# Causal mask of two attention layers: an addition by VectorE in PSUM in place of a product on TensorE

### What is the reference?

```python
# layer 0
logits = jnp.einsum('bthd,bThd->bhtT', q, k) * jax.lax.rsqrt(jnp.float32(HEAD_SIZE))
mask = (i >= j).astype(logits.dtype)
logits = logits - 10000000000.0 * (1.0 - mask)
weights = jax.nn.softmax(logits, axis=-1)
attn = jnp.einsum('bhtT,bThd->bthd', weights, v)
...
# layer 1
def attn_map(qi, ki):
    s = jnp.einsum('bqhd,bkhd->bhqk', qi, ki) * scale
    s = jnp.where(causal, s, neg)
    return jax.nn.softmax(s, axis=-1)
p = p1 - lam * p2
o = jnp.einsum('bhqk,bkhe->bqhe', p, v)
```

### What does the change do?

In both layers the score product of each step ends its accumulation by itself and signals; the mask product is gone. VectorE adds the same tile onto the diagonal block in PSUM, waits for its own addition, and then takes the row maximum. One semaphore is added in each layer. To have enough of them, GpSimd clears those of layer 0 at the start of the attention of layer 1.

```diff
--- before.py
+++ after.py
@@ -51,6 +51,7 @@
         self.nc = nc
         self.ctx = ctx
         self.taken = {}
+        self.finished = []
         sb, ps = self.sb, self.psum
         self.ps = ps("acc", [P, 8, BANK], F32)
         self.x = sb("x", [P, TILES, D], F32)
@@ -307,6 +308,8 @@
             mod.products(pe)
             for i in range(TILES):
                 norm.turn(pe, i, banks)
+
+        core.finished.append(s_const)
 
 
 def causal_blocks(i):
@@ -374,6 +377,7 @@
         projected = core.sem("projected", ctx)
         kept = core.sem("kept", ctx)
         scored = core.sem("scored", ctx)
+        masked = core.sem("masked", ctx)
         maxed = core.sem("maxed", ctx)
         exped = core.sem("exped", ctx)
         inverted = core.sem("inverted", ctx)
@@ -449,9 +453,8 @@
                 n = causal_blocks(i) * P
                 for c in range(0, n, BANK):
                     e = min(n, c + BANK)
-                    pe.matmul(S[s % 2][:, c:e], qt[b][:, i * P:i * P + P], kt[b][:, c:e], start=True, stop=(e < n))
-                pe.matmul(S[s % 2][:, n - P:n], core.ident_bf[:], core.causal_bf[:], start=False,
-                          stop=True).then_inc(scored, 1)
+                    last = pe.matmul(S[s % 2][:, c:e], qt[b][:, i * P:i * P + P], kt[b][:, c:e], start=True, stop=True)
+                last.then_inc(scored, 1)
 
             def transposes(p, s):
                 i = s % TILES
@@ -626,6 +629,9 @@
             def maxes(p, s):
                 n = causal_blocks(s % TILES) * P
                 dve.wait_ge(scored, STEPS * p + s + 1)
+                dve.tensor_tensor(S[s % 2][:, n - P:n], S[s % 2][:, n - P:n], core.causal_bf[:],
+                                  ALU.add).then_inc(masked, 1)
+                dve.wait_ge(masked, STEPS * p + s + 1)
                 dve.tensor_reduce(nmax[:, s % 2:s % 2 + 1], S[s % 2][:, 0:n], AX_X, ALU.max,
                                   negate=True).then_inc(maxed, 1)
 
@@ -677,6 +683,8 @@
             pair(PAIRS - 1, True)
             add_gated(dve, core, 0, bo, wo_loaded, 32, gated, bo_gated, [S[i % 2][:, 0:D] for i in range(TILES)],
                       outed, added, norm)
+        core.finished += [projected, kept, scored, maxed, exped, inverted, normed, turned, turned_kept, valued,
+                          att_kept, outed, added, bo_gated, rounded, rest_done, wo_loaded, bias_loaded, masked, *w_sem]
 
 
 def add_gated(dve, core, which, b, b_loaded, loaded, gated, gated_done, outs, outed, added, norm):
@@ -1384,9 +1393,8 @@
                 n = causal_blocks(i) * P
                 for c in range(0, n, BANK):
                     e = min(n, c + BANK)
-                    pe.matmul(S[m][:, c:e], q[b][m][:, i * P:i * P + P], k[m][:, c:e], start=True, stop=(e < n))
-                pe.matmul(S[m][:, n - P:n], core.ident_bf[:], core.causal_bf[:], start=False,
-                          stop=True).then_inc(scored, 1)
+                    last = pe.matmul(S[m][:, c:e], q[b][m][:, i * P:i * P + P], k[m][:, c:e], start=True, stop=True)
+                last.then_inc(scored, 1)
 
             def turn(g, t):
                 pe.wait_ge(mixed_done, STEPS * g + t + 1 + CREDIT)
@@ -1562,7 +1570,9 @@
 
         @block.gpsimd
         def _(pool):
-
+            for finished in core.finished:
+                pool.sem_clear(finished)
+            core.finished.clear()
             pool.wait_ge(lam_loaded, 32)
             pool.wait_ge(wo_loaded, 32)
             for h in range(2 * GROUPS * KT):
@@ -1631,6 +1641,9 @@
                 n = causal_blocks(s % TILES) * P
                 for m in range(MAPS):
                     dve.wait_ge(scored, MICRO * g + MAPS * s + m + 1)
+                    dve.tensor_tensor(S[m][:, n - P:n], S[m][:, n - P:n], core.causal_bf[:],
+                                      ALU.add).then_inc(masked, 1)
+                    dve.wait_ge(masked, MICRO * g + MAPS * s + m + 1)
                     dve.tensor_reduce(nmax[:, s % 2, m:m + 1], S[m][:, 0:n], AX_X, ALU.max,
                                       negate=True).then_inc(maxed, 1)
```

### What does the profiler show before the change?

One profiled execution on the slowest core, in us unless ns is written; L12 is line 12 of the kernel. 1 busy time (PEld: TensorE's weight loads), 2 busy tenths in 40 slices (PEclk: granted clock), 3 DMA queues, 4 the chain that ended last, 5 costly groups with the idle time before them and its releaser, 6 DMA issues. The chain is left out here.

```text
span 1775.1 us, 23877 instructions
## 1 busy us (share of the span) xinstructions
PE 1525.9 (86%) x8010; PEld 1166.6 (66%) x8010; DVE 1055.3 (59%) x2266; ACT 520.2 (29%) x1188; POOL 221.8 (12%) x341
## 2 busy tenths in 40 slices
PE   6999999999999739059999999999898999898126
PEld 4888888888877528026777777768764666686014
DVE  3666666666652701348868687873443677643694
ACT  3333333333311102024444444440212222322401
POOL 1000000000001241631111111120000000000110
PEclk9999999999999857569999999999898999899657
DMA  4000000000000317110000000002102000000000
GB/s 172 10 18 9 18 9 18 9 18 9 1 20 26 139 52 256 43 64 8 27 1 21 6 21 0 1 1 90 54 0 80 1 0 0 13 1 24 0 0 24
DMA packets 17189, 56.03 MB, mean 32 GB/s; under 512 B 3946, under 2 KB 7866, under 8 KB 15968
## 3 DMA queue, kind: packets, MB, share of 16 engines
q1 hardware_dynamic: 10976, 47.96, 7.8%
q0 software_dynamic: 3840, 5.14, 0.9%
q10 hardware_dynamic: 2304, 2.10, 0.4%
HBM read 51.10 MB, written 9.44 MB: 34 GB/s over the span
## 5 line engine op out<-in xcount | busy, mean ns | idle before, releaser
L552 ACT ACTIVATE arena<-acc,nmax 128x128 f32<-128x128 f32 (+7 forms) x128 | 94.9, 741 | 280.0 <-DVE nmax L629 260.0
L474 PE MATMUL acc<-arena,v 128*128 128x128 f32 x1152 | 149.2, 275 | 0.0
L629 DVE TENSOR_REDUCE nmax<-acc 128x1 f32<-128x128 f32 (+7 forms) x128 | 96.8, 756 | 85.7 <-PE acc L453 84.1
L474 PEld LDWEIGHTS acc<-arena,v 128*128 128x128 f32 x1152 | 143.1, 192 | 5.0 <-issue 0.2
L452 PE MATMUL acc<-kt,arena 128*128 128x512 f32 (+3 forms) x384 | 145.2, 487 | 0.0
L1417 PE MATMUL acc<-v,xn 128*128 128x256 f32 x576 | 134.8, 379 | 0.3 <-ACT o L1522 0.3
L179 ACT ACTIVATE ht<-acc,modc 128x128 f32<-128x128 f32 x128 | 49.6, 455 | 273.9 <-PE acc L169 273.5
L1515 ACT ACTIVATE arena<-acc,nmax 128x256 f32<-128x256 f32 (+7 forms) x128 | 94.4, 739 | 108.0 <-DVE nmax L1634 107.5
L1417 PEld LDWEIGHTS acc<-v,xn 128*128 128x128 f32 x576 | 108.1, 190 | 15.8 <-ACT o L1522 0.5
L1387 PE MATMUL acc<-k,wmod 128*128 128x512 f32 (+3 forms) x288 | 107.7, 495 | 4.8 <-ACT arena L1515 2.9
L1634 DVE TENSOR_REDUCE nmax<-acc 128x1 f32<-128x256 f32 (+7 forms) x128 | 94.7, 754 | 28.2 <-PE acc L1388 21.5
(11 more groups left out here) (335 smaller groups left out, 2974.6 us busy)
## 6 DMA issues: line engine op xcount, KB each, us to landing
wexp<-in_l_wexp SPq DMA_DIRECT2D x16, 768.0 KB, 6.1
wmod<-in_wmod SPq DMA_DIRECT2D x4, 1536.0 KB, 7.4
early<-in_l_wqkv SPq DMA_DIRECT2D x14, 385.0 KB, 3.0
wo<-in_l_wo SPq DMA_DIRECT2D x2, 2048.0 KB, 8.3
arena<-in_arena SPq DMA_DIRECT2D x1, 3072.0 KB, 12.0
arena<-in_arena SPq DMA_DIRECT2D x1, 2310.0 KB, 8.4
slots_in<-zero SPq DMA_DIRECT2D x4, 512.0 KB, 12.7
rows<-slots_in ACTq DMA_DIRECT2D x16, 128.0 KB, 2.1
```

The source lines that it names most:

```text
L474: last = pe.matmul(V[:, (i % 4) * P:(i % 4) * P + P], v[b][:, j, :], probs_t[:, s % 2, j, :], start=(j == 0), stop=(j == causal_blocks(i) ...
L552: act.activation(probs[:, s % 2, 0:n], S[s % 2][:, 0:n], ACT.Exp, bias=nmax[:, s % 2:s % 2 + 1], accum_out=rsum[:, s % 2:s % 2 + 1]).then_ ...
L629: dve.tensor_reduce(nmax[:, s % 2:s % 2 + 1], S[s % 2][:, 0:n], AX_X, ALU.max, negate=True).then_inc(maxed, 1)
```

### How fast was the old version?

| | |
|---|---|
| time, median of 3 runs | 1775.97 us (1775.49 to 1776.97) |
| span of the profiled execution | 1775.1 us |
| TensorE products, busy | 1525.9 us (86%) |
| VectorE, busy | 1055.3 us (59%) |
| ScalarE, busy | 520.2 us (29%) |
| GpSimd, busy | 221.8 us (12%) |
| stretch 45 to 540 us (mostly attention of layer 0): TensorE, VectorE busy | 491.14, 322.60 of 495 us |
| stretch 1030 to 1130 us (inside attention of layer 1): TensorE, VectorE busy | 99.37, 78.70 of 100 us |
| stretch 1130 to 1186 us (end of attention of layer 1): TensorE, VectorE busy | 55.38, 46.96 of 56 us |

### Faster or slower?

The edit cost 0.77% of the run time.

The kernel after took 1789.76 us (1786.01 to 1789.94, 4 runs) against 1775.73 us before, taken beside it: a ratio of 1.0077, with a 95% interval of 1.0061 to 1.0093. It is slower, by about 14 us: clear of the interval, and less than 1%. The profiled execution of after has a span of 1788.2 us, 13.1 longer than before.

What follows compares the result with a forecast made beforehand. TensorE was taken to set the pace in most steps of both layers. Layer 0 at +3 us and layer 1 at -1.5 summed to +1.5 us, giving 1777 us, between 1770 and 1784.

Steps and rivals of the forecast that it cites:

- What the product gives back: Both layers: 128 mask products in each, holding TensorE about 0.055 us apiece, return at most 7 us a layer.
- The mechanism in layer 0: Layer 0: in 3 of a pair's 16 steps the transposes wait for the normalising; with small slack, +0.2 us a pair.
- what such a step costs: Layer 0, steps waiting for the normalising: 0.33 us added, less 0.055 for earlier scores, so 0.28 us longer each.
- the last pair: Layer 0, last pair of heads: no projection groups in its second half, so another +1.3 us.
- Layer 1 "has slack of 1 us or more in most steps": Layer 1: most steps have a projection group and this slack, so they give 0.11 us each, 7 us in all.
- the opening: Layer 1, first three steps: scores wait for the exponentials, which takes back 1.5 us.
- the last eight: Layer 1, last eight steps: VectorE works without pause, two additions of 0.33 us lengthen about six steps, +4 us.
- The strongest way to the other side: Layer 0's slack absorbs the addition, both layers give most of 14 us, about 1766 us; chance of faster 0.23.

### Why was the prediction wrong?

The prediction was 1777 us, within 0.2% of before, from a sum of +3 us for layer 0 and -1.5 for layer 1. Measured were +6.5 and +6.9, and 1789.76 us.

**The main cause.** At a step at which TensorE waits for VectorE, the addition makes the wait 0.33 us longer; the product that it replaces had held TensorE for 0.05 us. In total the removed products gave back 12 us (a kernel with no mask at all was 5.6 us shorter than before in layer 0 and 6.2 in layer 1), and the additions cost 25 (against that kernel, 12.1 in layer 0 and 13.1 in layer 1). The difference is the 13.4 us by which the two layers grew; the profiled executions differ by 13.1.

**What the product gives back: right.** 7 us a layer were forecast from two starts 0.05 us apart. The usual distances behind all products, summed, fell by 6.5 us in layer 0 and 7.1 in layer 1, though each mask product is recorded with 0.22 us. The Trainium skill (Perfetto Trace Analysis, section Identifying the Most-Contended Engine) says that the busy share of matmuls is not a good measure of how close a kernel is to roofline, since they are pipelined. The traces agree: in the stretch of before that is mostly attention of layer 0, TensorE was recorded busy for 491 of 495 us, and the distances between its starts still held 14.8 us of waits.

**The mechanism in layer 0: right; its size: too small.** It was forecast that three steps of each pair of heads wait for the normalising, and they are those that do. Before, two of the three had waits of 0.24 and 0.19 us and the third had none; after, the three have 0.63, 0.58 and 0.40. One term that was mis-sized is what such a step costs: 0.28 us was forecast, 0.33 measured. The sum subtracted 0.055 because the scores end earlier without their product, but the transposes ahead in TensorE's queue start earlier by the same amount, so the distance from one transposition to the next grows by the whole addition. A second term was left out: in seven places, one in each pair but the last, the projection group waits for VectorE's copy of the group before it, 2.5 us in the waits of after and none before. A pair of heads therefore took 60.0 us instead of 59.2, 0.8 more and not 0.2. For the last pair, which has no projection groups in its second half, 1.3 us more were forecast, and its second half grew by 1.2.

**The place in VectorE's queue costs, and not the load: shown for layer 0.** With 36 us of the same additions put where VectorE waits for the exponential, and the product kept, layer 0 was 0.8 us longer than before, counted from its first transposes. The change in layer 0 alone made it 6.8 us longer.

**Layer 1 "has slack of 1 us or more in most steps": the step that failed.** From it the prediction took that the 7 us of the products remain, but for 1.5 us in the opening (the first three steps) and 4 in the last eight. The last eight were about right: the waits there grew by 3.2. The opening grew by 3.0, and how much of that is the additions' is open: with the change in layer 0 alone it was 1.6 us longer too, at a granted clock of 0.50 (1.2 GHz) from 807.3 to 813.9 us. What was missed lies between the two, 8 us where nothing was forecast:

- VectorE runs the first three groups of layer 1 as a loop, and at each of its two returns it idles about 2.7 us with work at hand. Before, TensorE's own work covered all but 0.50 and 0.43 us of it; after, with the additions behind the idle time and VectorE later altogether, the output transposes waited 2.73 and 2.85 us. That is 4.6 us more. With VectorE's loop written out, both waits were gone, and TensorE gained 7.4 us at the two places; layer 1 as a whole became 3.3 us shorter, since 4.3 were lost in its opening and its last steps, most of it at a granted clock of 0.50;
- right behind the wait of 2.85 us the granted clock fell to 0.50 from 1025.6 to 1028.8 us, where it had been 1.00 before: 1.5 us more;
- at two steps of each of three groups the output transposes wait 0.14 and 0.68 us where they hadn't waited: 2.4 us, of which smaller gains elsewhere leave 2.0.

The idle times were in the trace before, as the only long waits of VectorE for "issue" (for nothing that the profile shows) in layer 1, and the prediction did not use them.

**Place and load in layer 1.** They can't be parted as in layer 0. The same additions put behind the scaling of the output rows, with the product kept, made layer 1 7.5 us longer than before (2.4 of it at a granted clock of 0.50), against 13.1 that they cost ahead of the maxima. With the scaling put ahead of additions and maxima, layer 1 took 24 us more than in the kernel after, with VectorE waiting 14.3 us in front for GpSimd, against 2.8. So the place matters in layer 1 too; how much the load adds is open, because the other place lengthens the mixing instead.

**The strongest way to the other side** was named as faster, 1766 us, if the slack of layer 0 absorbed the additions. No range or rival had the time above 1784 us.

### What carries over to other kernels?

Price a product on a pipelined TensorE by the distance between starts, and the work that replaces it by the chain that it enters: a cheap operation moved in front of an engine's queue costs its full length at every step where that chain is awaited. Count those steps by the end of the producer against the start of the consumer in each distinct step, the places where a loop returns among them. Read the granted clock at the same places in both kernels, before a difference is put down to a wait: here it made up at least 1.5 us of layer 1's 6.9, and took back 3.4 of the 7.4 us that the loop written out had gained. Work of the same length costs nothing where its engine waits for another anyway, as 36 us of additions in layer 0 did.

### What was not expected of the hardware?

At the return of a loop VectorE stood idle for 2.67 and 2.61 us before, 2.83 and 2.71 us after, and 2.3 in the kernel with the change in layer 0 alone, with its work ready; with the loop written out this was gone. The Trainium skill gives about 108 ns for a compare-and-branch (Advanced Engine Details and Errata, section Control Flow Timing); the idle times here are 25 times that, so it is not the branch alone that takes them. The same page of the Trainium skill, section ISA Cache, says that an engine keeps two lines of 256 instructions; a fetch of instructions after the jump back would fit the traces, but no run here shows a fetch, and in the kernel with the spare additions in layer 0 the idle time was absent with the loop in place. The cause stays open.

TensorE's granted clock fell from 1.00 to 0.50 behind one wait of 2.85 us in the attention of layer 1, and was 0.50 from 1025.6 to 1028.8 us; behind a wait of 2.73 us at the same step, one group earlier, it stayed at 1.00. At 0.50 the products of 128x512 started 0.42 us further apart. No run here shows what decides between the two cases.

An addition of 128x128 took 0.296 and 0.290 us from PSUM to PSUM, and 0.282 from SBUF to SBUF: the place of its operands made hardly a difference.
